# Attention A with its PSUM banks shared out anew: exponentials over two heads, maxima over two banks and one by turns, another order at the beginning

## The chip, the cores and the metric

The kernel runs on one core of one Trainium2 chip. Its engines are TensorE (PE, with its weight loads as PEld), VectorE (DVE), ScalarE (ACT), GpSimd (POOL) and SyncE (SP), which here issues all DMAs. The metric is the device time of one execution in microseconds. PSUM has eight banks here, each of 128 partitions by 512 float32 columns.

## The reference, cut to what matters

Four layers with residuals work on x of 2 x 1024 tokens by 128: attention A, a mixture of experts, attention B (windows of 64 tokens), and the mixture of experts again. Only attention A is touched:

```python
x = x + attn_a(layernorm(x))
# attention A: 16 heads of width 8
q, k, v = heads(x @ W_query), heads(x @ W_key), heads(x @ W_value)
scores = einsum('bhqd,bhkd->bhqk', q, k)
scores = where(causal, -inf, scores) + alibi_bias
w = softmax(scores / sqrt(8), axis=-1)
ctx = einsum('bhqk,bhkd->bqhd', w, v).reshape(b, t, 128)
return ctx @ W_proj + b_proj
```

## The kernel before, in words

**Units.** The 2 batches and 16 heads make 8 units: one batch and a group of 4 heads (two pairs). Queries and keys are split into bfloat16 parts and stacked in the rows of `stacked_k_q`; the first head of a pair uses rows from 0, the second from 64, so that the matmuls of the two can run beside each other. Further rows, loaded from `in_key_rows` (the "fixed rows", L577, L579), carry the position bias and ones. For each unit there are two passes over the scores.

**First pass (S1, maxima).** `score_queries` (L1434 and on; matmuls L1455, causal strips L1469) fills a tile of scores with queries on the partitions, for both heads of a pair: two banks. `tile_maxima` (L1038 and on, L1052, DVE) takes the row maxima. `SCORES` lists the tiles of a unit: 18, of the kinds T20, T3, Y, F4, F5, F6, F7, T7 and T64. After the sixth and the last, `join` (L1060) forms the maxima of a half (512 queries); POOL splits them into three bfloat16 parts (L679 to L685), PE turns them (MAX, L1476), ACT copies them (L809), and SP puts them into the query rows by DMA (L625).

**Second pass (S2, PV).** A unit has ten steps (`STEPS`): a block of 128 keys against up to 512 queries of one half, for four heads. `score_keys` (L1490) computes the scores less the maximum with keys on the partitions, one head to one bank; `exps` (L819, ACT) takes the exponential into `probs`; POOL clears what is above the diagonal (L695); `weigh_values` (L1509) multiplies with the values, all four heads into the context bank, 6. After a half, ACT copies the context bank (CTX_COPY, L827) and the next half's first value products wait for that copy; PE turns the copy (CTX, `turn_ctx`, L1519), and DVE divides it (L1071, L1076). In unit 4 batch 0's context is turned (TURN, L1525) and projected (PROJECT, L1531) as well. In units 5 and 6 ACT and POOL also split expert weights (L876, L713), and in the last unit the first mixture of experts' norm and router are done early (`EARLY`).

**Banks.** Two rings hand out banks. Ring 1, read by DVE, has two slots of two banks (0, 1 and 2, 3) for QK, ROWS1, S1, CTX and PROJECT. Ring 2, read by ACT, has three slots of one bank (4, 5, 7) for XT, ROWS2, V, S2 (each head an entry), MAX and TURN. An entry on PE waits (`ring1_free`, `ring2_free`) until the entry that many slots back has been read.

**Order.** `attention_order` writes one list by hand; every engine goes through that list and issues its part of each entry, so each engine's row of instructions is fixed. A half step is one S2 entry of a pair of heads, then the maxima tiles of the next unit that are due (18 tiles spread over 20 half steps), then what stands beside it; the value products of the step before end a step. For unit 0 the maxima have no exponentials beside them. There `beside` puts other work between the tiles: the rows of batch 0 (ROWS2), the values (V), the transposed x of batch 1 (XT), and its projections to queries and keys.

**Beginning.** SP loads x (L560), weights and constants. DVE does statistics and the norm (L999, L1015), PE turns and projects (QK, L1410). Each projection is split: ACT copies the high part (`high_part`, L780), DVE subtracts (`rest_of`, L1024), ACT copies the middle part (MID, `middle_part`, L784), POOL gets the low part (`low_part`, L670). SP stores the parts (L587) and reads them back as rows of heads (L597, L598). The rows of unit 0 don't take that way: PE places them by a matmul with `select_s` (ROWS1, ROWS2, L1428), and DVE (L1033) or ACT (L794, `rows_copy`) copies them.

## Time and profile before

| | us |
|---|---|
| median of 3 runs | 687.99 |
| lowest and highest | 687.72, 693.37 |
| the profiled execution | 685.48 |
| its span | 683.8 |
| PE busy | 612.2 (90%) |
| DVE busy | 453.1 (66%) |
| ACT busy | 355.6 (52%) |
| POOL busy | 258.6 (38%) |

The span is the time from the first to the last recorded instruction of the profiled execution; 1.7 us of its own time lie around it. PE's busy time counts matmuls that overlap, so a busy PE is not a PE that does all it can. Attention A ends at about 286 us of the span; the rest belongs to the mixture of experts and attention B.

### The profile page before, as it was taken

To read this page: it belongs to the slowest core of one execution; us is meant where nothing else is said; L and a number is where in the kernel's file an instruction comes from. 1 tells how busy PE (TensorE), PEld (TensorE's weight loads), DVE (VectorE), ACT (ScalarE), POOL (GpSimd) and SP (SyncE) were. 2 spreads that over 40 slices of the span, in tenths; PEclk is the share of its full clock that TensorE was granted. 3 is DMA by queue.
4 is the path that set the end of the run, shared out by engine and by line. 5 is a ranking of instruction groups with operands and counts; after the bars stand their busy time and mean duration, and the time that the engine had idled before them with its cause. 6 is when DMAs were issued, how large, how long until landed. Compare 5 with 4: busy or idle time off the path is not lost. (4 is left out here: it accounts for less than half of the span.)

```text
span 683.8 us, 10779 instructions
## 1 busy us (share of the span) xinstructions
PE 612.2 (90%) x3863; PEld 334.8 (49%) x3864; DVE 453.1 (66%) x851; ACT 355.6 (52%) x664; POOL 258.6 (38%) x299
## 2 busy tenths in 40 slices
PE   4677888888888888899999999988998999999997
PEld 1243233232332323366666666644566666666564
DVE  5578888888797884168566474647986664847432
ACT  2534877777778687634343343546654533435331
POOL 2213122131124342165745555520102555554553
PEclk9888999999999998999999999999999999999999
DMA  5621333136402000210303003000003030030400
GB/s 137 175 67 41 55 103 86 50 59 83 150 3 64 2 2 2 61 64 1 125 1 124 1 11 114 0 1 1 1 1 126 0 95 30 2 123 1 155 17 16
DMA packets 29062, 36.76 MB, mean 54 GB/s; under 512 B 4412, under 2 KB 23492, under 8 KB 28996
## 3 DMA queue, kind: packets, MB, share of 16 engines
q1 hardware_dynamic: 29008, 36.07, 19.2%
q8 instruction: 31, 0.51, 0.3%
q14 instruction: 23, 0.19, 0.1%
HBM read 28.39 MB, written 7.47 MB: 52 GB/s over the span
## 5 line engine op out<-in xcount | busy, mean ns | idle before, releaser
L722 POOL TENSOR_TENSOR hidden<-gated,wide_or_masked 128x512 f32<-128x512 f32 x128 | 166.7, 1306 | 168.1 <-DVE gated L1268 64.8
L1052 DVE TENSOR_REDUCE tile_max<-ps 128x2 f32<-128x1024 f32 (+1 forms) x144 | 171.0, 1221 | 34.3 <-PE ps L1469 27.4
L819 ACT ACTIVATE probs<-ps 128x512 f32<-128x512 f32 (+1 forms) x320 | 155.4, 560 | 57.9 <-PE ps L1490 57.6
L1268 DVE SCALAR_TENSOR_TENSOR gated<-ps,bl_s,silu 128x512 f32<-128x512 f32 x128 | 95.8, 749 | 125.6 <-ACT silu L920 93.8
L920 ACT ACTIVATE silu<-ps,bl_s 128x512 f32<-128x512 f32 x128 | 88.1, 689 | 163.8 <-PE ps L1625 162.7
L1623 PE MATMUL ps<-xn_t_hi,w_lo 128*128 128x512 f32 x256 | 140.3, 548 | 1.1 <-DVE ctx_tok L1076 0.7
L1635 PE MATMUL ps<-hidden,w_s 128*128 128x512 f32 x256 | 130.5, 594 | 0.0
L1490 PE MATMUL ps<-stacked_k_q 54*128 54x512 bf16 (+3 forms) x384 | 84.0, 338 | 19.0 <-ACT probs L819 17.0
L1625 PE MATMUL ps<-xn_t_hi,w_hi 128*128 128x512 f32 x256 | 100.8, 394 | 0.0
L1624 PE MATMUL ps<-xn_t_lo,w_hi 128*128 128x512 f32 x256 | 99.8, 390 | 0.0
L695 POOL TENSOR_SCALAR_AFFINE_SELECT probs<-probs 128x512 f32<-128x512 f32 x64 | 39.9, 636 | 122.3 <-ACT probs L819 122.3
L1509 PE MATMUL ps<-probs,v_ones 128*9 128x512 f32 (+3 forms) x768 | 79.0, 500 | 4.8 <-ACT ctx_s L827 4.8
L1455 PE MATMUL ps<-stacked_k_q 51*128 51x512 bf16 (+3 forms) x384 | 70.1, 337 | 12.7 <-DVE tile_max L1052 8.0
L1490 PEld LDWEIGHTS ps<-stacked_k_q 54*128 54x128 bf16 x384 | 23.3, 94 | 102.3 <-ACT probs L819 87.8
L1623 PEld LDWEIGHTS ps<-xn_t_hi,w_lo 128*128 128x128 f32 x256 | 48.2, 188 | 29.5 <-issue 19.2
L1624 PEld LDWEIGHTS ps<-xn_t_lo,w_hi 128*128 128x128 f32 x256 | 48.4, 189 | 27.8 <-issue 22.0
L1635 PEld LDWEIGHTS ps<-hidden,w_s 128*128 128x128 f32 x256 | 47.3, 188 | 18.7 <-issue 7.0
L1625 PEld LDWEIGHTS ps<-xn_t_hi,w_hi 128*128 128x128 f32 x256 | 48.0, 187 | 11.1
L1455 PEld LDWEIGHTS ps<-stacked_k_q 51*128 51x128 bf16 x384 | 19.9, 96 | 23.3 <-DVE tile_max L1052 11.3
L477 POOL TENSOR_TENSOR rstd<-var_eps,minus_half 128x4 f32<-128x4 f32 x12 | 12.3, 1024 | 43.0 <-DVE var_eps L456 42.6
L1509 PEld LDWEIGHTS ps<-probs,v_ones 128*9 128x9 f32 x768 | 13.5, 89 | 29.3 <-ACT probs L819 12.7
L1469 PE MATMUL ps<-ident_b,causal_s 64*128 64x128 bf16 (+1 forms) x320 | 26.8, 212 | 0.0
(137 smaller groups left out, 627.1 us busy)
## 6 DMA issues: line engine op xcount, KB each, us to landing
wide_or_masked<-expert_weights SPq DMA_DIRECT2D x32, 512.0 KB, 5.7
qk_parts<-scratch SPq DMA_DIRECT2D x48, 128.0 KB, 2.4
stacked_k_q<-qk_parts SPq DMA_DIRECT2D x8, 288.0 KB, 10.1
scratch<-in_wl SPq DMA_DIRECT2D x1, 2048.0 KB, 9.9
stacked_k_q<-qk_parts SPq DMA_DIRECT2D x16, 96.0 KB, 2.6
stacked_k_q<-qk_parts SPq DMA_DIRECT2D x8, 192.0 KB, 5.5
w_s<-in_wl SPq DMA_DIRECT2D x2, 512.0 KB, 5.5
x_rolled<-in_x SPq DMA_DIRECT2D x2, 256.0 KB, 3.0
```

The lines of the kernel that those rows point to most:

```text
L722: nc.gpsimd.tensor_tensor(hidden[:, k % 3, :], gated[:, k % 2, :], ew_wide[f_index % 2][:, i // 2, :], ALU.mult).then_inc(s_hid, 1)
L819: nc.scalar.activation(probs[:, k % PROBS, h, 0:w], ps[:, ring2_bank(entry), 0:w], ACT.Exp, scale=A_SCALE).then_inc(s_ring2_read, 1)
L920: nc.scalar.activation(silu_s[:, k % 2, :], ps[:, 2 * (k % 2), :], ACT.Silu, bias=bl1_s[:, n, half:half + 1]).then_inc(s_silu, 1)
L1052: nc.vector.tensor_reduce(dst, src, AX.X, ALU.max, negate=True).then_inc(s_ring1_read, 1)
L1268: nc.vector.scalar_tensor_tensor(out=gated[:, k % 2, :], in0=ps[:, 2 * (k % 2) + 1, :], scalar=bl1_s[:, n, 2 + half:3 + half], in1=silu_s[ ...
L1455: ins = nc.tensor.matmul(ps[:, bank + g, at:at + w], q_rows[b][rows, i // QT, pair, i % QT * P:(i % QT + 1) * P], k_rows[b][rows, pair, ke ...
L1490: ins = nc.tensor.matmul(ps[:, ring2_bank(entry), at:at + w], k_rows[b][rows, 2 * hg + l, j * P:(j + 1) * P], q_rows[b][rows, c, 2 * hg + ...
L1509: ins = nc.tensor.matmul(ps[32 * h:32 * h + VCOLS, 6, q:q + w], v_s[:, b * TILES + j, hg * GROUP + h, :], probs[:, k % PROBS, h, at:at + w ...
L1623: nc.tensor.matmul(dst, w_lo, v_hi, start=start, stop=False)
L1624: nc.tensor.matmul(dst, w_hi, v_lo, start=False, stop=False)
L1625: return nc.tensor.matmul(dst, w_hi, v_hi, start=False, stop=stop)
L1635: nc.tensor.matmul(ps[:, y_bank(k // len(ITEMS)), :], w2_s[:, n, half, :], hidden[:, k % 3, :], start=False, stop=i == len(ITEMS) - 1).the ...
```

## The change

**Banks.** Ring 1 has a slot of two banks (0, 1) and a slot of one (2), which take turns by the entry's own number: even S1 entries, and CTX, use the first, odd ones the second. An entry waits for the last one of its own slot (`BEFORE1`). Ring 2 has two slots of two banks (3, 4 and 5, 6), and an S2 entry is now a pair of heads in one slot. The context bank is 7.

**Exponentials.** `score_keys` fills both banks, key block by key block with the two heads by turns; one ACTIVATE takes both heads, up to 1024 columns.

**Maxima.** `SCORES` has 24 tiles a unit: 12 for both heads, and 12 for one head (six tiles of before are cut into two). They alternate, and are spread over the same 20 half steps.

**Beginning.** SP loads the selection matrix, batch 0's fixed rows, the other weights and constants ahead of batch 1's x, and batch 1's fixed rows after it. ACT's copies of placed rows no longer wait for fixed rows; the first maxima tile waits for those of batch 0. The middle parts 2 and 3 go between the placed rows. Batch 1's QK use ring 2: ACT copies the high part and the raw float32 result, and POOL subtracts in place of DVE. The other pieces beside unit 0's tiles stand at new places.

The core of the diff (the code of the rest follows the same pattern):

```diff
-SCORES = [(k, l) for l in range(2) for k in ("T20", "T3")] + [("Y", 0), ("Y", 1)]
+BOTH = (0, 1)
+SCORES = [("T20", 0, BOTH), ("T3", 0, (0,)), ("T20", 1, BOTH), ("T3", 0, (1,)),
+          ("T3", 1, BOTH), ("Y", 0, (0,)), ("Y", 1, BOTH), ("Y", 0, (1,))]
...
+for _l in range(2):
+    for _two, _one, _g in (("F6", "F4", 0), ("F7", "F4", 1), ("T7", "F5", 0), ("T64", "F5", 1)):
+        SCORES += [(_two, _l, BOTH), (_one, _l, (_g,))]
...
-SLOTS = 2
-BANKS2 = (4, 5, 7)
+SLOT_BANKS = (0, 2)
+PAIR_BANKS = (3, 5)
+CTX_BANK = 7
...
+        _slot = 0 if _e[0] == "CTX" else _e[2] % 2
+        RING1[_e], BANK1[_e], BEFORE1[_e] = len(RING1), SLOT_BANKS[_slot], _last[_slot]
...
             load_x(1)
...
-            load_x(2)
-            load_x(3)
             sp.dma_start(select_s[:], select).then_inc(s_const, 16)
+            load_fixed(0)
...
+            load_x(2)
+            load_x(3)
+            load_fixed(1)
...
+            def rest_of(m):
+                pool.wait_ge(s_part1, 2 * BATCH + m + 1)
+                pool.wait_ge(s_ring2_read, RING2["QK", 1, m] + 1)
+                nc.gpsimd.tensor_tensor(rest_s[:, m % 2, :], rest_s[:, m % 2, :], part_s[:, m % 2, m // 2, 0, :],
+                                        ALU.subtract).then_inc(s_rest, 1)
...
-                if n == 0:
-                    act.wait_ge(s_fixed, 16 * 4 * BATCH)
...
-                nc.scalar.activation(probs[:, k % PROBS, h, 0:w], ps[:, ring2_bank(entry), 0:w], ACT.Exp,
+                bank = ring2_bank(entry)
+                nc.scalar.activation(probs[:, k % PROBS, 2 * l:2 * l + 2, 0:w], ps[:, bank:bank + 2, 0:w], ACT.Exp,
                                      scale=A_SCALE).then_inc(s_ring2_read, 1)
...
-                if RING1[entry] >= SLOTS:
-                    pe.wait_ge(s_ring1_read, RING1[entry] - SLOTS + 1)
+                if BEFORE1[entry] is not None:
+                    pe.wait_ge(s_ring1_read, BEFORE1[entry] + 1)
```

**The order at three places.** PE in the middle of unit 0, steps 4 to 6, before (L1490 scores of a head, L1455 and L1469 maxima tiles, L1519 the context's transposes, L1476 the maxima's, L1509 value products):

```order
L1509 MATMUL ps<-probs,v_ones 9x512 x4
L1490 MATMUL ps<-stacked_k_q 128x512 x2
L1519 MATMUL ps<-ident_s,ctx_s 128x128 x4
L1490 MATMUL ps<-stacked_k_q 128x512 x2
L1455 MATMUL ps<-stacked_k_q 128x512 x2
L1476 MATMUL ps<-ident_b,max_parts 48x128
L1509 MATMUL ps<-probs,v_ones 9x512 x4
```

The same place now (the same operations are L1524, L1489 and L1503, L1554, L1510 and L1544):

```order
L1544 MATMUL ps<-probs,v_ones 9x512 x4
L1524 MATMUL ps<-stacked_k_q 128x512 x2
L1489 MATMUL ps<-stacked_k_q 128x512 x2
L1503 MATMUL ps<-ident_b,causal_s 128x64 x4
L1554 MATMUL ps<-ident_s,ctx_s 128x128 x4
L1524 MATMUL ps<-stacked_k_q 128x512 x2
L1489 MATMUL ps<-stacked_k_q 128x512
L1510 MATMUL ps<-ident_b,max_parts 48x128
L1544 MATMUL ps<-probs,v_ones 9x512 x4
```

A tile for both heads now stands directly ahead of the context's transposes, where none stood between the scores and them, and a tile for one head behind them.

ACT in the beginning, before (L780 high parts, L784 middle parts, L794 placed rows, L800 values):

```order
L780 CAST scratch<-ps 128x512 x2
L784 CAST scratch<-scratch 128x512 x2
L780 CAST scratch<-ps 128x512 x2
L794 CAST stacked_k_q<-ps 48x512 x4
L784 CAST scratch<-scratch 128x512 x2
L794 CAST stacked_k_q<-ps 48x512 x8
L800 COPY v_ones<-ps 128x64x8 x2
```

And now (L802, L817, L825 and L831):

```order
L802 CAST scratch<-ps 128x512 x2
L817 CAST scratch<-scratch 128x512 x2
L802 CAST scratch<-ps 128x512 x2
L817 CAST scratch<-scratch 128x512
L825 CAST stacked_k_q<-ps 48x512 x2
L817 CAST scratch<-scratch 128x512
L825 CAST stacked_k_q<-ps 48x512 x10
L831 COPY v_ones<-ps 128x64x8 x2
```

Middle part 2 has moved ahead of the first placed rows, and part 3 ahead of the second.

POOL before the first exponentials' masks, before (L670 low parts, L679 to L685 the maxima's parts):

```order
L670 TENSOR_TENSOR scratch<-scratch 128x512 x4
L679 CAST max_parts<-neg_max 128x2x8
L681 TENSOR_TENSOR max_rest<-neg_max,max_parts 128x16
L683 CAST max_parts<-max_rest 128x2x8
L685 TENSOR_TENSOR max_parts<-max_rest,max_parts 128x2x8
L670 TENSOR_TENSOR scratch<-scratch 128x512 x4
L679 CAST max_parts<-neg_max 128x2x8
```

And now (L692 low parts, L686 the new subtractions):

```order
L692 TENSOR_TENSOR scratch<-scratch 128x512 x4
L701 CAST max_parts<-neg_max 128x2x8
L703 TENSOR_TENSOR max_rest<-neg_max,max_parts 128x16
L705 CAST max_parts<-max_rest 128x2x8
L707 TENSOR_TENSOR max_parts<-max_rest,max_parts 128x2x8
L686 TENSOR_TENSOR scratch<-scratch 128x512 x2
L692 TENSOR_TENSOR scratch<-scratch 128x512 x2
L686 TENSOR_TENSOR scratch<-scratch 128x512 x2
L692 TENSOR_TENSOR scratch<-scratch 128x512 x2
L701 CAST max_parts<-neg_max 128x2x8
```

Four subtractions of 512 columns have been added ahead of the second half's maxima.

## Rows read from the trace of the kernel before

**Rows 1.** Stages: from:to length, busy PE PEld DVE ACT POOL, clock, DMA share, GB/s

```profile
0.00:58.85 58.85, 34.94 (x179) 16.31 (x180) 37.48 (x81) 22.41 (x40) 13.94 (x21) 0.88 0.41 110
86.61:114.20 27.59, 24.16 (x243) 8.69 (x242) 22.82 (x25) 20.27 (x44) 6.64 (x16) 1.00 0.43 117
169.40:199.90 30.50, 27.25 (x267) 11.30 (x266) 25.35 (x29) 21.58 (x48) 6.64 (x16) 1.00 0.28 85
199.90:228.20 28.30, 24.61 (x243) 8.70 (x242) 22.79 (x25) 22.16 (x49) 11.69 (x20) 1.00 0.14 39
256.53:287.00 30.47, 24.81 (x179) 8.09 (x178) 9.29 (x45) 22.35 (x48) 6.97 (x14) 0.89 0.02 3
287.00:683.80 396.80, 378.23 (x1800) 246.34 (x1800) 243.40 (x555) 164.13 (x258) 180.89 (x144) 1.00 0.14 46
```

**Rows 2.** Timeline of a steady step: start, us, engine, line, operation [idle before <-releaser]

```profile
106.08 0.39 PE L1490 MATMUL ps<-stacked_k_q 54*128 54x512 bf16 x2
...
106.30 0.38 PE L1455 MATMUL ps<-stacked_k_q 51*128 51x512 bf16 x2
...
106.52 0.38 PE L1490 MATMUL ps<-stacked_k_q 54*128 54x512 bf16 x1
106.56 2.07 ACT L819 ACTIVATE probs<-ps 128x512 f32<-128x512 f32 x4 [0.70 <-PE ps L1490]
106.73 2.36 DVE L1052 TENSOR_REDUCE tile_max<-ps 128x2 f32<-128x1024 f32 x2 [0.30 <-PE ps L1455]
...
107.21 0.39 PE L1490 MATMUL ps<-stacked_k_q 54*128 54x512 bf16 x1 [0.31 <-ACT probs L819]
...
107.75 1.04 PE L1509 MATMUL ps<-probs,v_ones 128*9 128x512 f32 x8
...
108.72 0.40 PE L1490 MATMUL ps<-stacked_k_q 54*128 54x384 bf16 x4
```

**Rows 3.** Groups by line and shape, 62 to 285 us: busy us, mean ns | idle before

```profile
L819 ACT ACTIVATE probs<-ps 128x512 f32<-128x512 f32 x250 | 132.1, 604 | 44.0 <-PE ps L1490 43.7
L1052 DVE TENSOR_REDUCE tile_max<-ps 128x2 f32<-128x1024 f32 x84 | 100.2, 1222 | 14.0 <-PE ps L1469 9.1 <-PE ps L1455 4.8
...
L819 ACT ACTIVATE probs<-ps 128x256 f32<-128x256 f32 x64 | 20.2, 385 | 12.7 <-PE ps L1490 12.6
```

**Rows 4.** Timeline at the transposes of maxima and context, unit 1

```profile
89.61 0.82 PE L1490 MATMUL ps<-stacked_k_q 54*128 54x384 bf16 x3 [0.30 <-ACT probs L819]
...
93.66 0.39 PE L1455 MATMUL ps<-stacked_k_q 51*128 51x256 bf16 x4 [0.52 <-DVE tile_max L1052]
...
100.80 0.66 PE L1519 MATMUL ps<-ident_s,ctx_s 128*128 128x128 f32 x4
...
101.49 0.26 DVE L1071 RECIPROCAL ctx_rec<-ps 128x16 f32<-128x16 f32 x1 [0.77 <-PE ps L1519]
```

**Rows 5.** Timeline of two steps of the last unit

```profile
277.56 2.06 ACT L819 ACTIVATE probs<-ps 128x512 f32<-128x512 f32 x4 [0.25 <-PE ps L1490]
...
279.99 2.07 ACT L819 ACTIVATE probs<-ps 128x512 f32<-128x512 f32 x4 [0.37 <-PE ps L1490]
```

**Rows 6.** Timeline of the beginning

```profile
4.24 1.98 SPq L560 DMA_DIRECT2D x_rolled<-in_x  x4
...
10.59 1.64 DVE L999 BATCH_NORM_STATS2 stats<-x_rolled 128x6 f32<-128x128 f32 x8
...
14.76 0.69 DVE L1024 TENSOR_TENSOR scratch<-ps,scratch 128x512 f32<-128x512 f32 x1 [1.65 <-ACT scratch L780]
...
22.53 2.40 ACT L794 CAST stacked_k_q<-ps 48x512 bf16<-48x512 f32 x4 [3.95 <-DMA stacked_k_q<-in_key_rows]
...
25.64 2.26 POOL L670 TENSOR_TENSOR scratch<-scratch 128x512 bf16<-128x512 f32 x2 [6.72 <-ACT scratch L784]
...
31.42 1.23 DVE L1052 TENSOR_REDUCE tile_max<-ps 128x2 f32<-128x1024 f32 x1 [4.16 <-PE ps L1469]
```

**Rows 7.** DMA issues of the page: count, KB each, us from issue to landing

```profile
x_rolled<-in_x SPq DMA_DIRECT2D x2, 256.0 KB, 3.0
```

More of the change, by code:

```diff
@@ L346, in build @@
         s_rows = [[sem(f"score_rows_loaded_{b}_{n}") for n in ("first", "rest")] for b in range(BATCH)]
-        s_fixed = sem("fixed_rows_loaded")
+        s_fixed = [sem(f"fixed_rows_loaded_{b}") for b in range(BATCH)]
         s_rows0 = sem("first_rows_copied_by_act")
@@ L700, in _ @@
                     rstd_of(u)
+                if kind == "QK" and u:
+                    rest_of(n)
                 if kind == "MID":
@@ L1452, in score_queries @@
                 for n, (i, key, w, at) in enumerate(segs):
-                    for g in range(2):
+                    for g in heads:
                         rows = slice(ROW_TILE * g, ROW_TILE * g + MAX_ROWS_FROM)
-                        ins = nc.tensor.matmul(ps[:, bank + g, at:at + w],
+                        ins = nc.tensor.matmul(ps[:, bank + g - heads[0], at:at + w],
                                                q_rows[b][rows, i // QT, pair, i % QT * P:(i % QT + 1) * P],
@@ L1459, in score_queries @@
                 for strip in range(2 if diagonals else 0):
-                    for g in range(2):
+                    for g in heads:
                         rows = slice(ROW_TILE * g, ROW_TILE * (g + 1))
                         at = diagonals[0] + ROW_TILE * strip
-                        dst, unit = ps[:, bank + g, at:at + ROW_TILE], ident_b[rows, rows]
+                        dst, unit = ps[:, bank + g - heads[0], at:at + ROW_TILE], ident_b[rows, rows]
                         if len(diagonals) == 2:
                             apart = diagonals[1] - diagonals[0]
-                            dst = ps[:, bank + g, diagonals[0]:diagonals[1] + P].rearrange("p (e q) -> p e q", q=P)\
+                            dst = ps[:, bank + g - heads[0], diagonals[0]:diagonals[1] + P].rearrange("p (e q) -> p e q", q=P)\
                                 [:, 0::apart // P, ROW_TILE * strip:ROW_TILE * (strip + 1)]
```

155 lines of the change are left out of this document (84 added, 71 removed).

## The prediction

> **What bounds the kernel now.** I read three views in this order: busy time by stage, the timeline of one steady step, and the timelines of the places where the steps are not alike.
>
> The stages [rows 1] show which part the change can reach. The mixture of experts and attention B (287.00 to 683.80, 396.80 us) keep their code. The change acts on three stretches: a beginning of 58.85 us up to the first exponential, eight units of attention A, and in the last unit the exponentials without any maxima beside them. A plain unit lasts 27.59 us. In it DVE is busy 22.82 us and ACT 20.27 us, so neither is full. PE's 24.16 us hides waits too, since its matmuls overlap. No engine bounds a unit: an order in which each waits for another does.
>
> That order is read in one step [rows 2]. PE issues the exponentials' scores of two heads at 106.08, a maxima tile at 106.30 and the third head at 106.52. The fourth head has no free bank: it waits for the exponential of the first, which began at 106.56, and goes out at 107.21. Then come a maxima tile and the value products at 107.75; these hold PE for 0.97 us, to 108.72. From 106.08 to 108.72 is one step, 2.64 us. The next exponential can only begin after that, so ACT stood idle 0.70 us and DVE 0.30 us. The chain is: exponential, fourth head, value products, next step's first head.
>
> **The change, part by part.** Durations are those of the profiled execution (685.48 us, span 683.8); its time is 2.5 below the median of the runs shown (687.99), and I carry differences over to the median.
>
> *Exponentials over two heads.* A 512-wide one takes 604 ns, a 256-wide one 385 [rows 3], so 0.86 ns per column more. 1024 columns then take 0.60 + 0.43 = 1.03 us; four 512-wide ones in a row take 2.07 [rows 2], two 1024-wide ones about 0.49 less pipelining, some 1.95. ACT saves 0.1 per step, off the path. Bounds: 1.0 us, if a part of the 604 is paid once, and 1.21, if nothing is. What counts is the freed wait: both pairs now have a slot of their own. Between the third and the fourth head PE has room for one issue of 0.22, so 107.21 would have been 106.74: 0.47 less. Nine of ten steps have it (in step 1 the new ring waits as well, see below): about -4.0 us a unit.
>
> *Maxima tiles.* 18 two-bank tiles (1.22 us each, [rows 3]) become 12 of two banks and 12 of one. One bank is not in the trace. Two two-bank reads in a row take 2.36 [rows 2], so they start 1.14 apart, and one bank costs between 0.57 (half) and 1.14 (nothing saved). I take 1.22 - 0.53 = 0.69 for a single one and 0.61 apart: the nearest DVE row is a 512-wide subtraction out of PSUM, 0.69 [rows 6]. DVE's load a unit goes from 18 x 1.14 = 20.5 to 12 x 1.14 + 12 x 0.61 = 21.0: +0.5, beside PE's work. PE gets six more fills. A one-bank tile streams as long as a two-bank one, since the two heads' matmuls of a tile run beside each other (two 512-wide in 0.38, the next issue 0.22 later, [rows 2]): 6 x 0.27, with the causal strips = +1.6 us, on PE's row and so on the path.
>
> *The context's transposes.* They share slot 0 with the two-bank tiles and now wait until the two-bank tile just before them is read; before, they waited for the one before that and found their bank free (100.80, [rows 4]). In unit order a two-bank tile stands directly ahead of CTX(u,0): it is ready 0.5 after its issue, read for 1.22, and PE stands for 1.4 of these 1.7; queued behind are the next pair of scores, one maxima tile, the maxima's transpose and the value products, and ACT and DVE wait for them. At CTX(u-1,1) a one-bank tile lies between: PE waits 1.1, and the next two-bank tile waits for the context's read, 0.7 more (a wait that stood at 0.52 before, at 93.66). DVE had 0.77 idle at such a place [rows 4]. Sum: 1.4 + 1.1 + 0.7 - 0.5 = +2.7 a unit. Bounds: 0, if DVE is so far behind that tiles queue up, and 3.5.
>
> *The transposed maxima* take a two-bank slot. As before, the scores after them wait for the exponential just begun (89.61, [rows 4]), which lasts 1.03 and not 0.60: +0.45. Two waits for a one-bank slot in the step with three tiles: +0.3.
>
> Walking PE's row through one unit with these numbers I get step starts at 0, 1.8, 5.1, 9.7, 11.2, 14.6, 18.5, 20.6, 23.7, 25.7 and 28.6: steps 2 and 5, with the context, grow by 1.2 each; steps 3, 6 and 8 shrink by 0.6. A unit: -4.0 + 1.6 + 2.7 + 0.45 + 0.3 = +1.05, 28.6. Units 0 to 3: +4.2. Unit 4 (30.50, [rows 1]) has two context turns and two projections in slots too; each projection waits in the same manner: +1.8. In units 5 and 6 (28.30) ACT also splits weights; that 0.7 was on the old chain and gets cover: +0.4 each. Seven units: +6.8.
>
> *Last unit.* Four exponentials took 2.06 and the next group began 2.43 later (277.56, 279.99, [rows 5]). Without the wait ACT is full: 2 x 0.95 = 1.9. Nine steps at -0.5 are -4.5; the early norm's 1.2 of copies on ACT stay: -4.0 (bounds 0 and -5.5).
>
> *Beginning.* ACT's row copies waited 3.95 us for the fixed rows, until 22.53 [rows 6]; now they need not, and the middle parts go ahead of them instead of after 24.93. Against that, the second batch's x is issued after nine other DMAs (from 4.24 to about 9.3 us). Its landing, 3 us later [rows 7] and behind the fixed rows' packets, ends near 14; DVE's statistics (10.59 before), which stand ahead of its first subtraction (14.76), end near 15.7. All of the first chain shifts by 1 us. The first maxima tile comes 0.4 sooner; the second, which DVE awaited for 4.16 until 31.42, about 4 sooner, since it needs no new rows. Then DVE is nearly full: it has 0.69 x 4 less (subtractions for batch 1 go to POOL, in 1.13 each, 2.26 for two; the raw copies to ACT, 0.60 each like a 512-wide exponential), and I end at a first exponential at 54.4 for 58.85: -4.5. Cover: POOL has eight pieces of 1.13 = 9.0 us in the 11 us that are there; if that fails, ACT's middle parts stand ahead of the exponentials and the gain falls to -2. Bounds -8 and +1.
>
> Sum: -4.5 + 6.8 - 4.0 = -1.7: 683.8 for the profiled execution, 686.3 by the median.
>
> A rule weighed. ACT is busy 20.27 of 27.59 [rows 1], and a bank is released after 0.60. By the Trainium skill (Perfetto Trace Analysis, section Optimizing Scalar/DVE Operations), where these engines are not saturated but make others wait, instructions should be broken up, which speaks against the merge. The rows allow it little: a pair is free 0.48 + 1.03 + 0.05 = 1.56 us after its issue, and PE comes back for it after 0.22 + 0.3 + 0.22 + 0.3 + 0.97 = 2.0.
>
> **Rivals.**
> - *The context's waits are covered* (chance 0.28). With the fourth head's wait gone PE runs ahead, and its 2.7 at the context fall into time that it would have waited for DVE anyway; only one gap of DVE stays, 0.77 as before [rows 4]. A unit: 28.6 - 2.7 + 0.8 = 26.7. For it: DVE is the busiest engine of the unit after PE, and a full DVE hides a late PE. Against: behind the context stand ACT's scores as well. Units: 7 x -0.9, and -1.4 more in units 5 and 6; with -8.5 at both ends that is -16.2: 671.8.
> - *One-bank cover too short* (0.17). While DVE reads one bank (0.69), PE must do value products (0.97), scores (0.22) and the fill (0.43 to readiness), 1.62. Where this order comes up outside the context steps, I let DVE's lag take it in; if in four more steps it costs 0.43, a unit is 30.3: 7 x 1.7 = +12, 698.3. It decides from 1.2 us a unit more than I take, at a unit of 29.8. For it: three banks in place of four hold maxima.
> - *Late x* (0.07). If x lands after 18 us behind the fixed rows, the beginning gives nothing: 690.8.
> - *Merged exponentials hold PE* (0.03). If each step's scores wait 0.43 for the longer instruction, that is 10 x 0.43 x 7 = +30: 716. The page's rule would give this; the 1.56 against 2.0 speaks against it.
>
> **Numbers.** The forecast has 0.45. Within 1% (about what a measurement of this kernel can tell from no change) are my case and the late x: 0.52. Faster by over 1%, below 681.1, is the first rival: 0.28. Slower, above 694.9, are the second and the fourth: 0.20. The range, 671 to 697, takes in the first rival, the bounds of the beginning and most of what the context's wait can cost; the likeliest case alone has 679 to 693.
>
> **What would show it.** Right: units of 28 to 29 us; the fourth-head wait of about 0.3 to 0.5 per step gone from PE; PE waiting above 1 us for DVE ahead of the context's transposes; exponentials of 1.03 us; first exponential near 54; last unit's steps 1.9. Wrong: units below 27.5 or above 29.8, one-bank reads far from 0.69, or a beginning as long as before.

## The result, and the profile after

The changed kernel takes 715.06 us (median of 4 runs, 712.65 to 720.58), the kernel before beside it 687.86 (4 runs, 686.05 to 693.37): 1.0393 times as long, 95% interval 1.0348 to 1.0438. Slower, where 686.3 was forecast. The profiled execution took 713.02 us, its span is 711.3, so 27.5 more than the span of 683.8 before. Medians and ranges in this document take in all executions, ratios and their intervals only those in the faster of the chip's two states.

The view of busy time by stage of the changed kernel, with ScalarE's copies of the transposed maxima as borders of the units (from:to and length in us; busy PE, PEld, DVE, ACT, POOL; granted clock; share and GB/s of the DMA):

```profile
0.00:56.54 56.54, 34.34 (x189) 16.43 (x189) 37.63 (x84) 24.29 (x44) 16.99 (x24) 0.97 0.47 115
...
0.00:59.60 59.60, 36.47 (x207) 17.46 (x209) 40.28 (x88) 27.13 (x47) 19.75 (x30) 0.95 0.45 109
119.61:125.30 5.69, 3.93 (x45) 2.00 (x49) 3.67 (x7) 2.85 (x6) 1.53 (x3) 1.00 0.38 106
125.30:128.70 3.40, 3.40 (x26) 1.15 (x19) 1.70 (x2) 1.05 (x2) 0.33 (x1) 0.50 0.26 62
128.70:150.25 21.55, 18.02 (x176) 5.75 (x175) 18.01 (x24) 15.19 (x19) 4.73 (x13) 1.00 0.01 2
150.25:180.88 30.63, 25.34 (x242) 8.92 (x242) 23.37 (x31) 19.09 (x26) 6.59 (x16) 0.94 0.52 79
180.88:219.25 38.37, 30.32 (x266) 12.60 (x266) 26.32 (x35) 20.37 (x28) 6.58 (x16) 0.91 0.21 68
219.25:250.86 31.61, 25.38 (x242) 8.85 (x242) 23.47 (x31) 20.84 (x30) 11.64 (x20) 0.95 0.12 35
250.86:284.79 33.93, 26.25 (x223) 8.39 (x223) 22.40 (x37) 20.92 (x29) 11.66 (x21) 0.85 0.01 2
284.79:309.08 24.29, 20.57 (x160) 6.60 (x160) 7.41 (x32) 17.48 (x26) 5.31 (x8) 0.86 0.01 2
309.08:711.30 402.22, 382.97 (x1804) 249.65 (x1804) 246.20 (x557) 164.64 (x259) 180.99 (x145) 0.98 0.13 45
```

The same borders in the kernel before, where [rows 1] has others:

```profile
0.00:62.06 62.06, 37.67 (x201) 18.18 (x204) 40.42 (x85) 25.51 (x47) 15.28 (x26) 0.87 0.39 105
62.06:172.69 110.63, 97.50 (x966) 34.70 (x965) 91.29 (x95) 80.71 (x175) 26.88 (x65) 0.98 0.37 74
231.50:259.51 28.01, 24.19 (x230) 8.22 (x228) 22.20 (x32) 22.15 (x49) 11.86 (x21) 1.00 0.01 2
259.51:285.05 25.54, 22.13 (x160) 7.03 (x158) 7.06 (x32) 18.78 (x42) 5.25 (x8) 0.87 0.01 2
285.05:683.80 398.75, 378.88 (x1804) 246.76 (x1804) 243.95 (x557) 164.71 (x259) 181.00 (x145) 1.00 0.14 46
```

Differences: beginning -2.5; four plain intervals (119.61 - 59.60 is the first two, then 30.64 and 30.63, against 110.63 in all before) +10.7; unit 4 (180.88 to 219.25) +7.9; unit 5 +3.3; unit 6 +5.9; last unit -1.25; and +3.5 in the part behind attention A, whose code is the same. Sum +27.5.

Look at the clock column. Before, it is 1.00 from 66 to 260 us; now every unit has a stretch at 0.50, TensorE's lower level of 1.2 GHz, and in unit 6 it adds up to 10.2 us. Two parts differ from this. The last unit has 6.8 us at 1.2 GHz in both kernels (0.87 and 0.86). And ahead of the first exponential there are 13.7 us of it in the kernel before and only 3.4 in the changed one ([rows 1] has 0.88, here 0.97). Where it stands is seen in the timeline of the changed kernel, unit 2 to 3 (start, us, engine, line, operation, idle before):

```profile
119.80 0.39 PE L1524 MATMUL ps<-stacked_k_q 54*128 54x384 bf16 x4 [0.61 <-ACT probs L851]
...
123.44 0.63 PE L1554 MATMUL ps<-ident_s,ctx_s 128*128 128x128 f32 x4 [1.09 <-DVE tile_max L1082]
...
124.75 0.39 PE L1489 MATMUL ps<-stacked_k_q 51*128 51x256 bf16 x4 [0.46 <-DVE ctx_tok L1106]
...
125.19 1.82 PE L1544 MATMUL ps<-probs,v_ones 128*9 128x384 f32 x16
...
126.94 0.61 PE L1524 MATMUL ps<-stacked_k_q 54*128 54x512 bf16 x2
...
134.63 0.63 PE L1554 MATMUL ps<-ident_s,ctx_s 128*128 128x128 f32 x4 [1.42 <-DVE tile_max L1082]
...
146.04 1.05 PE L1544 MATMUL ps<-probs,v_ones 128*9 128x384 f32 x16 [0.18 <-POOL probs L717]
```

The context's transposes (L1554) wait 1.09 and 1.42 us, where they found their bank free before [rows 4]. Behind the first wait a group of 16 value products takes 1.82 us, where one at full clock takes 1.05 (at 146.04), and two scores 0.61 instead of 0.39 [rows 2]: the clock has fallen.

Groups by line and shape answer to [rows 3]:

```profile
L851 ACT ACTIVATE probs<-ps 128x1024 f32<-128x1024 f32 x125 | 123.9, 1026 | 72.6 <-PE ps L1524 72.1
L1082 DVE TENSOR_REDUCE tile_max<-ps 128x2 f32<-128x1024 f32 x49 | 59.9, 1222 | 16.2 <-PE ps L1503 14.3 <-PE ps L1489 1.1
...
L1082 DVE TENSOR_REDUCE tile_max<-ps 128x1 f32<-128x512 f32 x69 | 47.3, 686 | 6.0 <-PE ps L1489 3.1 <-PE ps L1503 2.3
```

Both new sizes came as estimated, 1.03 and 0.69 us. ACT's idle time is what grew, 72.6 us waiting for scores ahead of the wide exponentials, against 44.0.

What the pair slots were to bring can be read from TensorE's groups for the exponentials' scores over the whole span, before (L1490) and now (L1524):

```profile
L1490 PE MATMUL ps<-stacked_k_q 54*128 54x512 bf16 (+3 forms) x384 | 84.0, 338 | 19.0 <-ACT probs L819 17.0
L1524 PE MATMUL ps<-stacked_k_q 54*128 54x512 bf16 (+3 forms) x384 | 66.4, 352 | 7.9 <-ACT probs L851 7.7
```

TensorE's waits for exponentials fell from 17.0 to 7.7 us, and those for the fourth head are gone, as forecast. But all of them together had been 17.0 over eight units, 2.1 a unit.

In unit 4 the projections (L1566) wait like the contexts. Their additions (L1114) then stand on DVE, and ACT stands without scores for 3.55 us. The second projection runs at 1.2 GHz (1.87 us, where the first takes 1.13):

```profile
201.85 1.13 PE L1566 MATMUL ps<-attn_a_weights,ctx_t 128*128 128x128 f32 x8 [1.42 <-DVE tile_max L1082]
...
207.05 1.87 PE L1566 MATMUL ps<-attn_a_weights,ctx_t 128*128 128x128 f32 x8 [1.57 <-DVE tile_max L1082]
...
208.96 0.69 DVE L1114 TENSOR_TENSOR x_rolled<-ps,x_rolled 128x512 f32<-128x512 f32 x1 [2.05 <-PE ps L1566]
...
209.50 1.02 ACT L851 ACTIVATE probs<-ps 128x1024 f32<-128x1024 f32 x1 [3.55 <-PE ps L1524]
```

The last unit, to set beside [rows 5]:

```profile
298.35 1.02 ACT L851 ACTIVATE probs<-ps 128x1024 f32<-128x1024 f32 x1 [0.50 <-PE ps L1524]
...
300.26 1.02 ACT L851 ACTIVATE probs<-ps 128x1024 f32<-128x1024 f32 x1 [0.89 <-PE ps L1524]
...
301.30 4.80 ACT L851 ACTIVATE probs<-ps 128x1024 f32<-128x1024 f32 x5
```

From 299.4 on the clock is full, and from 301.30 five exponentials follow each other in 0.96 us each; ahead of that ACT waits for scores between them.

The beginning, beside [rows 6] and [rows 7], and the line of DMA issues:

```profile
16.88 0.87 DVE L1029 BATCH_NORM_STATS2 stats<-x_rolled 128x6 f32<-128x128 f32 x4 [6.26 <-DMA x_rolled<-in_x]
...
18.63 0.88 DVE L1029 BATCH_NORM_STATS2 stats<-x_rolled 128x6 f32<-128x128 f32 x4 [0.88 <-DMA x_rolled<-in_x]
...
20.30 1.28 DVE L1053 TENSOR_TENSOR scratch<-ps,scratch 128x512 f32<-128x512 f32 x2
...
x_rolled<-in_x SPq DMA_DIRECT2D x2, 256.0 KB, 5.3
```

The 5.3 us are the median of an early and a late piece. x's last piece is usable at 18.63, and the first rest part begins at 20.30 instead of 14.76. The first exponential still comes at 56.54, 2.3 earlier than before. That difference can't be put down to the new order: five more kernels below (a2, a3, a4, c1, c2) run the same instructions up to there, and their first exponentials come at 56.80 to 61.69, in the main later where more of the beginning ran at 1.2 GHz. With 13.7 us of it, as before had, the changed beginning takes 61.69 us (c1) where the old one takes 58.85.

### The profile page after: what moved, and what is told of

It is laid out like the page before. It is cut to its first block and busy times, and to the rows that moved or that the text cites. A ratio compares the mean times of both kernels' runs of the same rounds, so it can differ in the third digit from the quotient of the medians.

```text
span 711.3 us, 10670 instructions
## 1 busy us (share of the span) xinstructions
PE 622.9 (88%) x3864; PEld 338.6 (48%) x3864; DVE 459.0 (65%) x895; ACT 347.2 (49%) x508; POOL 262.6 (37%) x303
## 5 line engine op out<-in xcount | busy, mean ns | idle before, releaser
L1082 DVE TENSOR_REDUCE tile_max<-ps 128x2 f32<-128x1024 f32 (+1 forms) x192 | 176.1, 954 | 51.0 <-PE ps L1503 43.2
L851 ACT ACTIVATE probs<-ps 128x1024 f32<-128x1024 f32 (+1 forms) x160 | 144.8, 940 | 92.3 <-PE ps L1524 91.7
L1489 PE MATMUL ps<-stacked_k_q 51*128 51x512 bf16 (+3 forms) x384 | 78.4, 344 | 16.5 <-DVE tile_max L1082 10.0
L1544 PE MATMUL ps<-probs,v_ones 128*9 128x512 f32 (+3 forms) x768 | 84.8, 534 | 7.1 <-ACT ctx_s L859 4.7
L1524 PE MATMUL ps<-stacked_k_q 54*128 54x512 bf16 (+3 forms) x384 | 66.4, 352 | 7.9 <-ACT probs L851 7.7
L1524 PEld LDWEIGHTS ps<-stacked_k_q 54*128 54x128 bf16 x384 | 17.9, 95 | 75.4 <-ACT probs L851 53.5
L1489 PEld LDWEIGHTS ps<-stacked_k_q 51*128 51x128 bf16 x384 | 23.8, 97 | 43.7 <-DVE tile_max L1082 27.2
L1544 PEld LDWEIGHTS ps<-probs,v_ones 128*9 128x9 f32 x768 | 14.6, 92 | 34.2 <-issue 21.4
L490 POOL TENSOR_TENSOR rstd<-var_eps,minus_half 128x4 f32<-128x4 f32 x12 | 12.3, 1024 | 43.2 <-DVE var_eps L469 42.9
L1503 PE MATMUL ps<-ident_b,causal_s 64*128 64x128 bf16 (+1 forms) x320 | 27.4, 214 | 0.0
```

Of the source, the lines that this page charges most:

```text
L851: nc.scalar.activation(probs[:, k % PROBS, 2 * l:2 * l + 2, 0:w], ps[:, bank:bank + 2, 0:w], ACT.Exp, scale=A_SCALE).then_inc(s_ring2_read, 1)
L1082: nc.vector.tensor_reduce(dst, src, AX.X, ALU.max, negate=True).then_inc(s_ring1_read, 1)
L1489: ins = nc.tensor.matmul(ps[:, bank + g - heads[0], at:at + w], q_rows[b][rows, i // QT, pair, i % QT * P:(i % QT + 1) * P], k_rows[b][row ...
L1524: ins = nc.tensor.matmul(ps[:, ring2_bank(entry) + g, at:at + w], k_rows[b][rows, 2 * hg + l, j * P:(j + 1) * P], q_rows[b][rows, c, 2 * h ...
L1544: ins = nc.tensor.matmul(ps[32 * h:32 * h + VCOLS, CTX_BANK, q:q + w], v_s[:, b * TILES + j, hg * GROUP + h, :], probs[:, k % PROBS, h, at ...
```

## The experiments

"Unit" is the distance between two ScalarE copies of transposed maxima. Each run has a short name in brackets. Ratios are against the kernel before in the same comparison.

### Undoing parts of the changed kernel

**Load order** (a1).

```
 load_x(0); load_x(1); ident, w_q, w_k
+load_x(2); load_x(3)
 select
-load_fixed(0)
 w_v, w_proj, ident_b, causal
-load_x(2); load_x(3)
+load_fixed(0)
 load_fixed(1)
```

> The changed kernel with the loads in the order of the kernel before (the last two of x behind w_q and w_k, both batches' fixed rows at the end); all else as changed. Late loads theory: in the changed kernel the statistics waited 6.3 us for x's last pieces and the rest parts began at 20.3 us where they began at 14.8 before; with the old order they begin near 15, the first exponential comes 3 to 4 us ahead of 56.5, near 53, and the time falls by as much, from 715 to about 711. Rival, the beginning is bound by the chain of parts, rows and maxima behind the loads (POOL's low parts held exponentials until 56.5): the first exponential moves by under 1.5 us and the time by under 1.5 us.

711.28 us, ratio 1.0366 (1.0336 to 1.0397); first exponential at 55.46, 1.1 earlier. The exponential moved as the rival had it, the time as the theory had it (about 711), and neither decides: 2.0 of the 2.3 us between the two spans lie behind attention A, and 10.2 us at 1.2 GHz now stood between 33 and 47 us, where the changed kernel had one stretch of 3.4. Kernels with as much at 1.2 GHz ahead of the first exponential can be compared: with 10.2 us it comes at 55.46 here and at 59.74 with late loads (a3); with 3.4 us at 51.43 (e3) and at 56.54 or 58.55 (changed, c2). So the late loads cost 4 to 7 us, and d1 finds 5.0.

**Contexts one pair later, the first half's in the one-bank slot** (a2).

```
-if (s, l) == (5, 0): order.append(("CTX", u, 0))
-if u and (s, l) == (2, 0): order.append(("CTX", u - 1, 1))
...
 order.append(("S2", u, 2 * s + l))
+if (s, l) == (5, 1): order.append(("CTX", u, 0))
+if u and (s, l) == (2, 1): order.append(("CTX", u - 1, 1))
...
-_slot = 0 if _e[0] == "CTX" else _e[2] % 2
+_slot = 1 - _e[2] if _e[0] == "CTX" and _e[1] < UNITS - 1 else 0 if _e[0] == "CTX" else _e[2] % 2
```

> The changed kernel with the context's transposes one pair of score tiles later in the order, and those of the first half in the one-bank slot (units 0 to 6): TensorE then meets a slot that was read some time ago. Theory of the context's waits: TensorE's waits of 1.09 and 1.42 us ahead of them, with the stretch at 1.2 GHz that stands behind them in every unit, are what makes a unit 30.6 us instead of 27.6. Without them the unit comes to 28.3 to 29 us, eight units give back 12 to 18 us, and the time is near 700 (697 to 703). Rival, the maxima's chain (VectorE's reads of 1.2 and 0.7 us by turns, each waited for by the next fill of its slot) sets the unit: the wait only moves to the next fill, the unit stays above 30 us, and the time is 711 to 716.

708.67 us, 1.0318 (1.0299 to 1.0337). The stages show why it is between both theories:

```profile
118.94:149.19 30.25, 25.26 (x242) 8.86 (x242) 23.32 (x31) 19.10 (x25) 6.62 (x16) 0.94 0.11 28
149.19:178.01 28.82, 23.81 (x242) 8.46 (x242) 23.32 (x31) 18.91 (x25) 6.62 (x16) 1.00 0.59 84
```

Same instructions, two units in a row. Without a fall of the clock the unit is 28.82 us, with one 30.25: one stretch costs 1.4 us. Moving the contexts alone is worth 30.63 - 30.25 = 0.4. It took away only one of the waits, that of 1.42 us; the other stayed at its new place, in the unit without a fall too:

```profile
153.02 0.63 PE L1554 MATMUL ps<-ident_s,ctx_s 128*128 128x128 f32 x4 [0.97 <-DVE tile_max L1082]
...
154.33 0.39 PE L1489 MATMUL ps<-stacked_k_q 51*128 51x256 bf16 x4 [0.68 <-DVE ctx_tok L1106]
```

**Work in the waits** (a3): six matmuls whose result nobody reads, "fillers", ahead of each context.

```
 pe.wait_ge(s_ctx_copied, ...)
+follows = ("S2", u + half, 5 if half else 11)
+ring2_free(follows)
+for _ in range(6):
+    nc.tensor.matmul(ps[:, ring2_bank(follows), 0:3 * P].rearrange("p (n c) -> p n c", n=3), ident_b[:],
+                     select_s[:, 0, 0, :, :], start=True, stop=True)
 ring1_free(entry)
```

> The changed kernel with six matmuls of 384 columns, whose result nobody reads, in TensorE's wait ahead of each context transpose (into the pair slot that the next scores overwrite). They change no wait of another engine. Clock theory: the stretches at 1.2 GHz of some 3.4 us in each unit follow from these waits; with work in the waits they are gone, TensorE's busy time without the fillers falls by 1.2 us a unit, the unit from 30.6 to about 29.4 us, and the time to about 705. Rival, the clock's fall costs nothing since VectorE and ScalarE are late anyway: the stretches may go but the unit stays within 0.3 us of 30.6 and the time at 713 to 717. Third case, the fillers leave the stretches where they are: then the wait is not what they follow from, and the time rises by up to 3 us.

708.71 us (one run at 702.04), 1.0294 (1.0246 to 1.0341). The clock theory holds in the units: no fall between 72 and 228 us, and a plain unit is

```profile
93.52:122.59 29.07, 26.02 (x254) 9.51 (x254) 23.36 (x31) 18.90 (x25) 6.61 (x16) 1.00 0.41 111
```

29.07 instead of 30.6, though TensorE does more. The total gained less, 6.4 against the changed kernel: 20.5 us at 1.2 GHz fell in 30 to 72 us this time, where the changed kernel had 10.2, and the first exponential came at 59.74.

**Contexts and projections later** (c1), the two PROJECT entries moved from (6, 0), (7, 0) to (6, 1), (7, 1), with slots 1 and 0.

> The contexts moved as in a2_ctx_later, and the two projections of unit 4 moved in the same way (one pair of score tiles later, each into the slot that was filled longest ago). Theory of the just-filled slot: in the changed kernel the projections stood behind maxima tiles filled a moment before in the same slot (TensorE waits of 1.42 and 1.57 us, ScalarE without scores for 2.1 and 3.6 us), and that made unit 4 some 7.8 us longer than a plain one; in their new places unit 4 falls from the 36.5 us of a2_ctx_later to 31 to 33.5 and the time from 708.7 to 704 to 706. Rival, the unit pays for the projections' and additions' own work on the maxima's engine (1.38 us of VectorE each, and the slots held through them): unit 4 stays above 35.5 us and the time within 1 us of a2_ctx_later.

705.08 us, 1.0263 (1.0216 to 1.0310). Plain units 28.82, all without a fall; unit 4 came between the theory's 33.5 and the rival's 35.5, the time where the theory had it. Unit 4 of a2 stands first, then two of this run:

```profile
178.01:214.49 36.48, 28.72 (x266) 11.36 (x266) 26.29 (x35) 20.32 (x29) 6.62 (x16) 0.95 0.22 71
...
123.85:152.67 28.82, 23.82 (x242) 8.47 (x242) 23.32 (x31) 18.90 (x25) 6.62 (x16) 1.00 0.12 30
181.50:215.87 34.37, 27.10 (x266) 11.48 (x266) 26.29 (x35) 20.09 (x29) 6.62 (x16) 1.00 0.24 75
```

Of the 36.48 - 34.37 = 2.1 us one stretch at 1.2 GHz, which a2's unit 4 had (0.95) and this one didn't, is 1.4; the projections' places carry 0.7, so the rival was nearer. 34.37 - 28.82 = 5.6 us is what they and their additions cost over the slots even at 2.4 GHz (30.50 - 27.59 = 2.9 before [rows 1]). That the time met the theory's is chance: between the spans of a2 and c1 the part behind attention A gave 4.0 us (13.7 us at 1.2 GHz there became 3.4), and the beginning, the same code, took 4.9 more.

**Later contexts and fillers** (c2): c1 with four such matmuls ahead of each second-half context.

> c1_ctx_project_later with four matmuls of 384 columns, whose result nobody reads, ahead of the context transposes of each unit's second half. If cluster of waits there is what the stretch at 1.2 GHz follows from, it is gone from units 1 to 6, each of them then lasts 28.6 to 28.9 us as unit 3 of a2_ctx_later did, where no such stretch fell (28.82), and the time is 699 to 703. If the stretch comes from somewhere else, units 1 and 2 stay at 30.2 us and the time is that of c1_ctx_project_later or above.

702.39 us, 1.0217 (1.0171 to 1.0262). Units 1 to 3 at 28.8, as without fillers in c1, so they show nothing about the fall there; in unit 5 the clock fell for 10.2 us in spite of them (33.4 us). The waits make a fall likely but don't fix it.

**One exponential per head again** (a4), in the pair slots: two of `ps[:, bank + g, 0:w]` for one of `ps[:, bank:bank + 2, 0:w]`, the slot released by the second.

> The changed kernel with two exponentials of 512 elements in each pair slot in place of one of 1024; slots and order as changed. The 1024-wide form takes 1.03 us and two of 512 take 1.2, so ScalarE works 20.3 instead of 19.1 us in a unit, and each pair slot comes free 0.1 to 0.2 us later. If the slots' release by ScalarE decides, a unit grows by 1.5 to 3 us and the time by 10 to 20 us, to 725 to 735. If the maxima's slots decide, it grows by under 0.6 us a unit and the time stays below 720.

717.25 us (708.70 to 720.02), 1.0349 (1.0279 to 1.0419): by the time it can't be told from the changed kernel. ScalarE's release of the pair slots doesn't decide, since a unit didn't grow by 1.5 to 3 us. The unit without a fall:

```profile
125.27:154.95 29.68, 23.82 (x242) 8.49 (x242) 23.47 (x31) 20.06 (x46) 6.62 (x16) 1.00 0.11 29
```

29.68 against 29.07 (a3, with fillers), and with one stretch at 1.2 GHz 30.97 and 31.27 against 30.63: merging is worth 0.3 to 0.6 us a unit.

### One part in the kernel before

**The maxima's half alone** (b1): 24 tiles over banks 0, 1 and bank 2, contexts in the first slot; ring 2 as before, banks 4, 5, 7.

> The kernel before with the maxima's half of the change alone: 24 maxima tiles over a two-bank and a one-bank slot, contexts in the two-bank slot; the exponentials stay one head each over three one-bank slots, and the loads stay in their order. Theory of the maxima's part: the context's waits, the extra fills and the clock's fall come with the slots, so the unit goes from 27.6 to about 30 us and the time to 700 to 708. Rival, the two pair slots of the exponentials cost it (two slots are fewer than three): here the unit stays within 0.7 us of 27.6 and the time at 687 to 694.

730.52 us, 1.0637 (1.0588 to 1.0685): slower than theory and rival said, and slower than the whole change. 12 us of it is the beginning (first exponential at 70.92, with some 26 us at 1.2 GHz ahead of it), where I had placed the second batch's projections myself; that part says nothing. The plain unit does:

```profile
106.20:137.16 30.96, 25.06 (x244) 9.10 (x242) 23.64 (x31) 20.38 (x45) 6.67 (x16) 1.00 0.38 104
```

+3.4 us a unit with the clock at 2.4 GHz.

**The same with later contexts** (e1).

> b1_maxima_slots (730.5 us; units of 30.96 us at 2.4 GHz) with the contexts moved one pair of score tiles later as in a2_ctx_later. If the context's waits carry what the maxima's slots cost, a unit falls by 2 to 2.7 us to 28.3 to 29 and the time to 710 to 715. Rival, after d4_ctx_waits, where the same waits cost only 0.76 us a unit in the kernel before: a unit falls by 0.3 to 1 us to 30 to 30.7, and the time to 723 to 728; then the rest of the 3.4 us is the 24 tiles over a two-bank and a one-bank slot themselves.

A median of 735.40 us (723.45 to 735.98), with no ratio; the units between 80 and 245 us ran at full clock and can be read:

```profile
105.00:135.89 30.89, 25.47 (x244) 9.26 (x242) 23.70 (x31) 20.41 (x46) 6.67 (x16) 1.00 0.38 104
```

0.07 us a unit, less than either text had. This doesn't show that the waits at the contexts are free, as the move left most of them standing: 1.08, 0.47 and 1.42 us in a unit of b1 became 0.88, 0.68 and, behind the second context, 0.68. What they cost together stays open; only d4, next, prices one.

**Only the context's wait** (d4), now for the tile just filled.

```
 pe.wait_ge(s_ctx_copied, 2 * u + half + 1)
-ring1_free(entry)
+pe.wait_ge(s_ring1_read, RING1[entry])
```

> The kernel before with one wait strengthened: TensorE transposes a context only when the maxima tile just filled has been read, as the slots of the changed kernel force it, where before it needed the tile ahead of that. Theory of the context's waits: two waits of 1.1 to 1.4 us a unit, of which 2 to 2.7 us end on the path: a unit lasts 29.6 to 30.3 us instead of 27.6 even at 2.4 GHz, more if stretches at 1.2 GHz arise, and the time is 704 to 710. Rival, TensorE makes up for them since ScalarE has scores in its three slots: the unit grows by less than 1 us and the time stays below 696.

695.01 us, 1.0092 (1.0061 to 1.0124). First the wait, then the stage:

```profile
124.35 0.63 PE L1519 MATMUL ps<-ident_s,ctx_s 128*128 128x128 f32 x4 [1.42 <-DVE tile_max L1052]
...
132.23 0.63 PE L1519 MATMUL ps<-ident_s,ctx_s 128*128 128x128 f32 x4
```

```profile
120.52:148.88 28.36, 24.03 (x244) 8.67 (x242) 22.90 (x25) 20.27 (x46) 6.63 (x16) 1.00 0.12 30
```

One of the two contexts waits, the other finds its tile read. +0.8 us a unit, the rival's case, and no fall of the clock behind this single wait of 1.42 us from 69 to 266 us. The last unit had 13.7 us at 1.2 GHz and took 27.8 us, where the kernel before had 6.8 and took 25.5.

**Only the beginning's order** (c3).

```
-("ROWS1", 0, 0), ("ROWS2", 0, 0), ("ROWS1", 0, 1), ("ROWS2", 0, 1),
-("MID", 0, 2), ("MID", 0, 3), ("NORMALISE", 1, 0)
+("ROWS1", 0, 0), ("MID", 0, 2), ("ROWS2", 0, 0), ("MID", 0, 3), ("ROWS1", 0, 1), ("ROWS2", 0, 1),
+("NORMALISE", 1, 0)
...
-if n == 0: act.wait_ge(s_fixed, 16 * 4 * BATCH)
...
+if hg == 0 and r == 0: pe.wait_ge(s_fixed[b], 16 * 4)
```

> The kernel before with the order of its beginning changed alone: middle parts ahead of the rows' placement, ScalarE's first copy no longer waiting for the fixed rows of both batches, each batch's fixed rows waited for by the scores that need them; loads, slots and exponentials as before. Theory, this part of the change is a gain by itself: ScalarE's wait of 3.95 us at 22.5 goes, the first exponential comes 1.5 to 3 us ahead of 58.85, and the time falls to 684.5 to 686. Rival, the maxima of unit 0 on VectorE bound the beginning, and the wait gone from ScalarE shows up ahead of them: the first exponential moves by less than 1 us, and the time is 686.5 to 688.

682.03 us, 0.9914 (0.9886 to 0.9941): a larger gain than the theory had. In the profiled execution the first exponential comes at 54.53, 4.3 earlier; 2 us of that are given back behind attention A, where 6.8 us fell to 1.2 GHz, so that the span is 681.6 for 683.8.

**The same with the changed load order** (d1).

> c3_before_beginning (682.0 us) with the changed kernel's order of loads: fixed rows of the first batch ahead of the value and projection weights, x's last two pieces behind both, the second batch's fixed rows last. Late loads theory: the statistics of x's second half stand on VectorE ahead of the first rest part, which then begins near 20 us instead of 14.7; nothing later takes these 5.5 us up, as every maximum of unit 0 comes behind them on the same engine, so the first exponential moves from 54.5 to 58 to 60 and the time to 685.5 to 687.5. Rival, the slack of the later chain absorbs it, as a1_load_order gained only 1.1 us at the first exponential: it moves by under 1.5 us and the time stays below 683.5.

687.64 us, 0.9992 (0.9973 to 1.0012). The first exponential moves from 54.53 to 59.53. The late loads theory holds: they cost 687.64 - 682.03 = 5.6 us (5.0 between the two spans), all that the new order had gained.

```profile
17.25 0.87 DVE L1000 BATCH_NORM_STATS2 stats<-x_rolled 128x6 f32<-128x128 f32 x4 [6.85 <-DMA x_rolled<-in_x]
...
20.65 1.28 DVE L1025 TENSOR_TENSOR scratch<-ps,scratch 128x512 f32<-128x512 f32 x2
```

**Fillers in the beginning** (d2): c3 with two such matmuls into the contexts' bank ahead of each maxima tile of unit 0 from the fourth on.

> c3_before_beginning with two matmuls of 384 columns, whose result nobody reads, ahead of each maxima tile of unit 0 from the fourth on, into the contexts' bank, which is not in use yet. Clock theory for the beginning: the stretches at 1.2 GHz of 37.6 to 44.4 and 54.6 to 61.5 us follow from TensorE's waits for maxima; with work there they go, the second batch's f32 projections take 1.1 instead of 1.87 us each, and the first exponential and the time come 1 to 2 us earlier (680 to 681). Rival, VectorE's maxima bound this stretch and the clock costs nothing: within 0.7 us of 682.0, or up to 1.5 us later where the fillers delay a tile.

681.07 us, 0.9898 (0.9853 to 0.9943). No fall in the beginning, first exponential at 52.34, 2.2 earlier; the time gained 1 or nothing, as its interval takes in that of c3. Behind attention A the 6.8 us at 1.2 GHz now lay in two places, and that part was 1.0 longer.

### The beginning's gain, taken further

**The second batch's projections in ring 2, the subtraction on POOL** (d3), on top of c3: `rest_of` on VectorE for batch 0 only, `high_part` copies the raw values too, QK(1, m) one at a time behind fills 10, 11, 14, 15.

> c3_before_beginning with one more part of the change: the second batch's projections in the exponentials' slots, copied by ScalarE, the rest part subtracted on POOL, one at a time between maxima tiles. VectorE bound theory: VectorE loses four subtractions of 0.69 us and its waits for them (1.71, 1.01, 0.70 and 0.44 us), of which 3 to 5 us stood ahead of the first exponential, which comes at 50 to 52 us, and the time is 678 to 680.5. Rival, ScalarE's and POOL's chain for these parts (a copy of 0.6, a subtraction of 1.2 on POOL, a middle part of 0.6, a low part of 1.2) now stands ahead of the first exponentials on ScalarE, as in the changed kernel where they came at 56.5: no gain, 681.5 to 685.

677.99 us, 0.9859 (0.9812 to 0.9906), the fastest of all. First exponential at 51.26, units as before:

```profile
0.00:51.26 51.26, 34.44 (x180) 15.87 (x180) 37.28 (x79) 24.09 (x45) 17.03 (x24) 0.93 0.49 127
82.39:109.98 27.59, 24.15 (x244) 8.58 (x242) 22.83 (x25) 20.26 (x46) 6.63 (x16) 1.00 0.43 117
```

**With fillers too** (e2).

> d3_qk_pool with the matmuls without use of d2_fillers_beginning. If both gains add (d3_qk_pool 677.99; in d2_fillers_beginning the first exponential came 2.2 us earlier and the time fell by 1), the first exponential comes at 49.5 to 50.5 and the time is 676 to 677.3. Rival, the second batch's f32 projections no longer stand ahead of VectorE, so the clock costs nothing there: 677.7 to 679.

681.57 us, 0.9888 (0.9858 to 0.9918), first exponential at 52.31, later than both texts had: the gains don't add, and the fillers may cost. Of the 2.7 us between the spans of e2 and d3, 2.0 lie behind attention A, with 6.8 us at 1.2 GHz against none.

**Everything mended but the slots** (e3): c2 with the old load order.

> c2_later_fillers (702.4 us) with the loads in the order of the kernel before: the changed kernel with every cost undone that the runs found apart from the slots. Theory of the slots: the units stay at 28.8 us against 27.6 before, unit 4 at 34.4 against 30.5, and the time is 697 to 701, still over 1% slower than the kernel before. Rival, the beginning, once its loads are early, gains what it gained in c3_before_beginning and d3_qk_pool (first exponential near 51): 692 to 695.

698.63 us, 1.0107 (1.0053 to 1.0160). First exponential at 51.43, plain units 28.76:

```profile
0.00:51.43 51.43, 35.11 (x188) 16.58 (x189) 37.69 (x84) 24.16 (x44) 17.05 (x24) 0.97 0.48 126
84.57:113.33 28.76, 24.60 (x246) 8.79 (x246) 23.33 (x31) 18.91 (x26) 6.61 (x16) 1.00 0.41 112
```

The time is the theory's. At full clock a plain unit is 1.2 us longer and unit 4 3.9 (34.3): the new slots, with their 24 tiles and the merged exponentials, are a loss by themselves. On top come 10.2 us at 1.2 GHz in unit 6 and 10.2 behind attention A.

## Why the prediction was wrong

The units at full clock, side by side:

| plain unit at 2.4 GHz | us |
|---|---|
| before | 27.59 |
| before, context waits for the tile just filled (d4) | 28.36 |
| before, maxima's slots (b1; contexts later, e1) | 30.96; 30.89 |
| changed, one exponential per head (a4) | 29.68 |
| changed, fillers in the waits (a3) | 29.07 |
| changed, contexts later (a2, c1) | 28.82 |
| forecast | 28.6 |

Two kinds of step failed. The sum had no term for TensorE's clock, and most of its terms for the slots were too favourable. With the stretches at 1.2 GHz taken out at 1.4 us each, the units 0 to 3 cost +6.5 (forecast +4.2), unit 4 +5.1 (+1.8), unit 5 +1.9 (+0.4), unit 6 +1.7 (+0.4), the last unit -1.25 (-4.0) and the beginning -2.5 (-4.5): +11.4 where -1.7 was forecast. The clock makes the other 16 of the 27.5 us.

*The clock.* No term and no rival had it. The prediction counted waits in microseconds and took every matmul at its duration of 2.4 GHz, though [rows 1] showed 0.88 in the beginning and 0.89 in the last unit. One stretch costs 1.4 us (a2), and a3, whose fillers took the stretches away, has 29.07 for 30.63 and in unit 4, which had two, 35.47 for 38.37. The plain units have one each, unit 4 two, unit 5 one, unit 6 three: from 94 to 285 us that is 9 x 1.4 = 12.6, and with the part behind attention A (+3.5) about 16. This is more than half of the miss. What makes the clock fall is not shown: it stands behind the new waits in the changed kernel, but the plain units of b1 have such waits without a fall. And the 3.5 may be chance, since the code there is the same.

By the Trainium skill (TensorE: Matmul & The Clock Gate, section "A second HAM failure mode: psum-queue depth-cycling"), short idles between groups of matmuls, with PSUM banks used in turn, can come often enough to make the clock go up and down. The trace agrees at 125.30, behind idles of 1.09 and 0.46 us; the plain units of b1, with 1.08, 0.47 and 1.42, kept 2.4 GHz.

*The unit at full clock.* The forecast of +1.05 met +1.5, and that it is near is luck, as two terms were off by more and in opposite directions. For the maxima's half it had 1.6 for six more fills, 2.7 for the context and 0.3 for one-bank slots, 4.6 in all; b1 measured 3.4. Of the 2.7, the waits came in their predicted length (1.09 and 1.42), but not their price: d4 finds 0.8 for one of 1.42, which the sum took in full. If the other costs as much, the tiles themselves cost 1.8, about what was put down; if it costs nothing, 2.6. Which of the two holds, and how the tiles' cost divides between more fills and the short cover of a one-bank read, was not tried.

For the pair slots and the merge it had -4.0 and +0.45, so -3.55; they gave 29.07 - 30.96 = -1.9, of which the slots are 1.3 (a4 against b1) and the merge 0.6. Nine freed waits of 0.47 were more than TensorE's row ever showed: its waits for exponentials were 2.1 us a unit in all, 0.31 at the place that the sum took as its pattern (107.21, [rows 2]).

*Unit 4*, +1.8 forecast: +7.9. Two falls are 2.9 of it (a3), the places of contexts and projections 1.1 (35.47 in a3 against 34.37 in c1), and the other 3.9 the plain unit's own cost with two turns, projections and additions in slots of three banks. The term was mis-sized, its mechanism was right.

*Unit 6*, +0.4: +5.9, of which three stretches are 4.2 and the plain unit's 1.5 most of the rest. Unit 5, +0.4: +3.3, of which 1.4 is one stretch.

*Last unit*, -4.0: -1.25. From 301.30, at full clock, ACT is full, 0.96 us an exponential and 1.92 a step, as forecast; 6.8 us of the unit ran at 1.2 GHz, where TensorE could not feed it. The kernel before had the same 6.8 us there. The step that failed is that [rows 5], two steps behind them, stood for all nine.

*Beginning*, -4.5: -2.3. Landing near 14 us was wrong: x was there at 18.63. The rival "late x" had the mechanism, the point (18 us) and nearly the price (4.5; d1 measured 5.6), with a chance of 0.07. The -2.3 itself is luck of the clock: the changed beginning had 3.4 us at 1.2 GHz against 13.7 before, and with as much it takes 61.69 (c1), longer than the 58.85 before. With early loads the changed kernel's first exponential comes at 51.43 (e3), or at 55.46 with 10.2 us at 1.2 GHz (a1).

*The other rivals.* "Covered" is near what d4 shows of one context wait, and still the unit was not 26.7, as the pair slots and the merge gained 1.9 where 3.55 had been put down. "One-bank cover too short" gives the measured unit (30.3 against 30.6) in the main by another mechanism, since 1.4 of the 2.0 us above the forecast are the clock; that its total of 698.3 is near what e3 measured is chance. "Merged exponentials hold PE" is refuted by TensorE's waits for exponentials, 7.7 us for 17.0, and by a4: split, the unit is longer by 0.3 to 0.6. So the rule of the Trainium skill that the prediction weighed (Perfetto Trace Analysis, section Optimizing Scalar/DVE Operations), which says that breaking up instructions may help, found no case here: 29.68 us against 29.07 a unit.

## What to carry to other kernels

A change of shares in PSUM is priced at its slots, one part at a time: here the merge gained 0.3 to 0.6 us a unit and its slots 1.3, and the maxima's slots that made room for them cost 3.4. Where waits on TensorE are added, ask what its clock does behind them, and price a fall in a sum of its own. Compare two beginnings or two units only where as much of them ran at 1.2 GHz. And when a bundle is slower, take it apart before dropping it: its reordered beginning, with the loads left where they were, makes the kernel before 1.4% faster.
